# A one-sequence-per-core transformer layer: earlier loads, the embedding sum ahead of the convolution weights, and v/o low parts in turn

## The chip, the cores and the metric

The kernel runs on the 8 cores of one Trainium2 chip. The time is that of the slowest core in device microseconds; the kernel before takes 91.55 us (median of 3 runs). Each core works on one of 8 sequences and shares no data with the others.

## The reference

The input is 8 sequences of 512 token numbers. Three parts follow each other, each added to what goes in:

```python
x = emb_table[sequences] * sqrt(128) + positional_encoding(512, 128)   # 512 x 128 per sequence
x = transpose(x)                                  # 128 channels x 512 positions
xc = causal_conv(x, conv_w, taps=3) + conv_b      # 128 x 512
y0 = concat(x,  einsum('jt,jk->kt', softmax(x,  over channels), spos0))   # 256 x 512
y1 = concat(xc, einsum('jt,jk->kt', softmax(xc, over channels), spos1))   # 256 x 512
h = concat(y0, y1)                                # 512 rows x 512 columns
n = layernorm(h)
h = h + n + causal_attention(layernorm(n) * gamma + beta, qkv) @ o_proj   # one head of 512
h = h + int8_ffn(h, weight, bias)                 # rounds to 255 levels, integer product, rescales
```

The softmax in the first part runs over the 128 channels of one position; its product with spos is the "ext" half of y0 and of y1. The kernel makes its products in split form: an operand is written as a high part (rounded to fp32r) and a low part (what is left), and a product is the sum of high by high, high by low, and low by high.

## The kernel before

Each core holds its whole sequence. The rows of h lie as four tiles of 128 x 512: tile 0 is the transposed embedding x, tile 1 its ext half, tile 2 the convolution, tile 3 the convolution's ext half. Query and key weights are multiplied into one 512 x 512 matrix ("qk"), value and output weights into another ("vo"). Both products are made in the kernel, while the embedding part waits for its data: four chunks c of 128 rows, three split terms each, four column tiles j. Chunk by chunk, ACT rounds the raw weights to the high part and DVE or POOL subtracts it from the raw weights for the low part.

Five engines run in parallel, each through its own list of instructions, in the order in which its block ends (lines 419 and following for POOL, 578 for ACT, 866 for PE, 1186 for DVE, and lines 274 to 299 for SP, which only issues DMAs). Semaphores alone tie them together, and an engine that waits holds up all that stands behind in its list. No scheduler reorders anything.

The front part, up to about 30 us, does this:

- SP issues the loads of the qk weights' chunks 0 to 2 (raw_qk), of the token numbers (idx, L275), of the positions (pos_sb, L280), of the convolution weights (L281, L282) and of the two spos matrices (spos_f, L283). Then it waits at L284 for `gathered[2]`, the third gather, and issues by `pair` (L272) the load of chunk 3 of the qk weights and those of the four chunks of the v/o weights (raw_vo), 512 KB each.
- POOL builds constants and then gathers the embedding rows: four indirect DMAs of 128 rows (L323), tile xs, each of which writes descriptors first; between the first and the second it issues a memset (`issued`, L327). It then makes the tile tok_h (L338), the low part of q's chunk 3 (L332), four low parts of the v weights (L344), and the constants of the layernorm (L358 to L368). The DMAs of POOL go through the queue q0, those of SP through q1, both on the same 16 DMA engines.
- DVE makes the low parts of qk chunks 0 to 2 (L930), for the first q part of which it waits for the memset `issued`; then the parts of the convolution weights (L942 and L930, tile conv_lo), then xs = gathered rows x sqrt(128) + positions in four pieces (L972), the maximum of xs (L975), softmax (L984, L986), and low parts of v/o weights (L930, tile wvo_lo) among the statistics of h (L1000, L1004).
- ACT makes high parts (copy, L455), the exponentials of the softmax (L469), and the convolution with its bias, tile h (L486).
- PE makes qk products (L716), the transposes of xs (L665), the convolution (L684), transposes of the softmax (L673) and of the convolution (L700), the ext products (L648), the first half of vo (tiles 0 and 1 of each chunk, L743), then the second half among the transposes of the normalised h (tiles z, L755).

All later work (the products with z, scores, softmax, the output of the attention, the quantised product) is in order behind this and is not changed.

Lines on which the change rests:

```python
            sp.wait_ge(gathered[2], 16)
            pair(raw_qk, wqk, 3, qk_loaded)
            for c in range(NT):
                pair(raw_vo, wvo, c, vo_loaded)
```

Of the kernel before, what the change touches and what calls it, by code (L numbers as in the profile page):

```python
# [24 lines left out]
P = 128  # L25
T = 512
E = 128
NT = T // P
# [22 lines left out]
def cols(i, n=1):  # L51
    return slice(i * P, (i + n) * P)
# [6 lines left out]
def program(nc, x_idx, emb, pos, conv_w, conv_b, spos, wqk, wvo, gamma, beta, ffn_w, ffn_b, out):  # L59
    with ExitStack() as ctx:  # L60
# [8 lines left out]
        issued = sb("issued", [P, 1])  # L69
# [98 lines left out]
        q1_loaded = sem("q1_loaded")  # L168
        qk_loaded = [sem(f"qk_loaded{c}") for c in range(NT)]
# [8 lines left out]
        gather_issued = sem("gather_issued")  # L178
# [3 lines left out]
        wq_late_lo_ready = sem("wq_late_lo_ready")  # L182
# [86 lines left out]
        @block.sync  # L269
        def _(sp):  # L270
            def pair(dst, src, c, loaded):
                sp.dma_start(dst[:, c, :, :], src[c * P:(c + 1) * P, :, :]).then_inc(loaded[c], 16)  # L272

            sp.dma_start(raw_qk[:, 0, 0, :], wqk[0:P, 0, :]).then_inc(q0_loaded, 16)
            sp.dma_start(idx[:, :], x_idx).then_inc(idx_loaded, 16)  # L275
            sp.dma_start(raw_qk[:, 1, 0, :], wqk[P:2 * P, 0, :]).then_inc(q1_loaded, 16)
            sp.dma_start(raw_qk[:, 1, 1, :], wqk[P:2 * P, 1, :]).then_inc(qk_loaded[1], 16)
            for a in range(2):
                sp.dma_start(raw_qk[:, 2, a, :], wqk[2 * P:3 * P, a, :]).then_inc(qk_loaded[2], 16)
# [11 lines left out]
            sp.wait_ge(wq_late_lo_ready, 1)  # L291
# [12 lines left out]
        def _(pool):  # L304
# [24 lines left out]
            def wq_late_lo_part(c):  # L329

                pool.wait_ge(wqk_hi_ready, c + 1)
                pool.tensor_tensor(wqk_lo[:, c, 0, :], raw_qk[:, c, 0, :], wqk_hi[:, c, 0, :].bitcast(F32),  # L332
                                   ALU.subtract).then_inc(wq_late_lo_ready, 1)

            def tok_h():

                pool.wait_ge(x_lo_ready, 1)
                pool.tensor_tensor(h[:, 0, :], x_hi[:, PAD:].bitcast(F32), x_lo[:, PAD:].bitcast(F32), ALU.add)\  # L338
                    .then_inc(h_ready[0], 1)
# [113 lines left out]
        def _(act):  # L453
# [3 lines left out]
            def weight_hi(raw, hi, c, loaded, ready):  # L457
                act.wait_ge(loaded[c], 2 * 16 if loaded is qk_loaded and c == 2 else 16)
                copy(hi[:, c, :, :], raw[:, c, :, :]).then_inc(ready, 1)

            def wq_hi(c, loaded):

                act.wait_ge(loaded, 16)
                copy(wqk_hi[:, c, 0, :], raw_qk[:, c, 0, :]).then_inc(wqk_hi_ready, 1)

# [7 lines left out]
            def tok_x():  # L473

                act.wait_ge(x_ps, 1)
                copy(x_hi[:, PAD:], x_bank[:, :]).then_inc(x_hi_ready, 1)

# [165 lines left out]
        def _(pe):  # L643
# [32 lines left out]
            def tok_conv():  # L676
                pe.wait_ge(small_split, 4)
                pe.wait_ge(x_hi_ready, 1)
                for n, w in enumerate((conv_hi, conv_lo, conv_hi)):
                    if n == 2:  # L680
# [21 lines left out]

            def qk_terms(c, terms):

                for n in terms:
# [7 lines left out]
                    if n == 0 and c != 2:  # L713
                        pe.wait_ge(wk_hi_ready, (1, 2, 2, 3)[c])
# [4 lines left out]
            def qk_last(tiles):  # L719

                c = NT - 1
                pe.wait_ge(wq_late_lo_ready, 1)
# [4 lines left out]
            def vo_chunk(pair, c):  # L727

                if pair == 0:
                    pe.wait_ge(wvo_hi_ready, c + 1)  # L730
                tiles = (2 * pair, 2 * pair + 1)
                order = [(n, j) for n in range(3) for j in tiles]
                if c == NT - 1:
                    order.sort(key=lambda nj: nj[1])
                for k, (n, j) in enumerate(order):
                    l, r = ((wvo_hi, wvo_hi), (wvo_hi, wvo_lo), (wvo_lo, wvo_hi))[n]
                    if pair == 0 and n == 1:
                        pe.wait_ge(wo_lo_ready, c + 1)
                    if pair == 0 and n == 2:
                        pe.wait_ge(wvo_lo_ready, c + 1)  # L740
                    if pair == 1 and c == 0 and n == 0:
                        pe.wait_ge(qk_lo_ready, QK_ORDER.index(j) + 1)
# [130 lines left out]
            qk_terms(2, (2,))  # L873
            tok_conv()
            tok_sel(0)
# [4 lines left out]
            vo_chunk(0, 0)  # L880
            vo_chunk(0, 1)
            tok_sel(1)
            vo_chunk(0, 2)
            vo_chunk(0, 3)
            tok_ext(1)
            vo_chunk(1, 0)
            z_t(0)
            vo_chunk(1, 1)
            z_t(1)
            vo_chunk(1, 2)  # L890
            z_t(2)
            vo_chunk(1, 3)
# [35 lines left out]
        def _(dve):  # L928
# [26 lines left out]
            def wk_lo_part(c):  # L955
                dve.wait_ge(*((wqk_hi_ready, 3) if c == 2 else (wk_hi_ready, (1, 2, 2, 3)[c])))
# [9 lines left out]

            def tok_xs():
# [6 lines left out]
                dve.wait_ge(xs_ready, NT)  # L974
                dve.tensor_reduce(nmx[:, 0, :], xs[:, :, :], AX_X, ALU.max, negate=True).then_inc(tok_max, 1)  # L975
# [214 lines left out]
            dve.wait_ge(gather_issued, 1)  # L1190
# [15 lines left out]
            wo_lo_part(0)  # L1206
            h_statistics(1, 0)
            h_means(1, 0)
            h_statistics(2, 2)
# [3 lines left out]
            h_statistics(3, 1)  # L1213
            wo_lo_part(3)
            tok_sel_lo(1)
            h_means(3, 1)
            h_means(3, 2)
            qk_lo_part(0)
            qk_lo_part(1)
# [122 lines left out]
```

## Time and profile before

| what | us |
|---|---|
| median of 3 runs (lowest 91.45, highest 92.09) | 91.55 |
| the profiled execution, whole | 90.51 |
| its span on the slowest core (core 7), first to last instruction | 88.7 |
| spans of the eight cores | 87.1 to 88.7 |
| busy on core 7: PE | 80.7 |
| busy on core 7: DVE | 65.9 |
| busy on core 7: POOL | 46.2 |
| busy on core 7: ACT | 42.4 |

The profiled execution is one of several and the median is made over others, so the two times differ. The rest of the profiled execution, 90.51 less 88.7, lies ahead of the first instruction and behind the last. PE is busy for 91% of the span, but of this the first part is the products that wait for weights and embeddings, and there it stands still at times; behind about 30 us it works nearly without a break.

### The profile page before, as it was taken

How to read it: one execution, taken by the hardware profiler on the slowest of the kernel's cores; microseconds unless marked ns; L12 is line 12 of the kernel's file. 1: busy time of each engine (PE TensorE's matmuls, PEld its weight loads, DVE VectorE, ACT ScalarE, POOL GpSimd, SP SyncE). 2: the span in 40 equal slices, each digit the busy share in tenths (PEclk: the TensorE clock that was granted, in tenths of full speed). 3: DMA queues.
4: the chain of work that ended last, by engine and by line, in shares of the span. 5: the costliest groups of instructions: out<-in, count | busy, mean ns of one | idle time of the engine just before them, and what ended most of it. 6: DMA issues, size and time to landing. Idle time of an engine off the chain costs nothing.

```text
span 88.7 us, 1328 instructions; the slowest of 8 cores (87.1 to 88.7 us)
## 1 busy us (share of the span) xinstructions
PE 80.7 (91%) x452; PEld 64.7 (73%) x452; DVE 65.9 (74%) x127; ACT 42.4 (48%) x93; POOL 46.2 (52%) x73
## 2 busy tenths in 40 slices
PE   5999698999999799999999999999999999998710
PEld 5974575758876478887799989889999867854500
DVE  0243739589999978999999399889657737889860
ACT  4212040857899527976092202341368548558200
POOL 5057800138739878869600800069963602677860
PEclk9999999999999999999999999999999999999998
DMA  1997942999997200000000000000000000030035
GB/s 36 296 131 213 313 106 39 292 231 273 317 335 210 87 0 4 0 0 7 7 0 0 0 0 0 0 0 7 0 0 0 0 0 0 0 118 0 0 144 211
DMA packets 4502, 7.49 MB, mean 84 GB/s; under 512 B 976, under 2 KB 2000, under 8 KB 4496
## 3 DMA queue, kind: packets, MB, share of 16 engines
q1 hardware_dynamic: 3936, 6.63, 27.1%
q10 hardware_dynamic: 432, 0.52, 1.6%
q0 software_dynamic: 128, 0.26, 1.3%
q8 instruction: 3, 0.05, 0.2%
q14 instruction: 3, 0.02, 0.1%
HBM read 6.36 MB, written 1.05 MB: 84 GB/s over the span
## 4 chain that ended last, share of the span: by engine, by line
PE 58%; DMA 18%; ACT 6%; POOL 5%; issue 5%; DVE 2%; SPq 1%; DVEq 0%; POOLq 0%
PE acc L648 13%; PE acc L766 13%; DMA raw_vo<-in_wvo 9%; PE acc L743 6%; DMA xs<-in_emb,idx 6%; PE tr L792 6%; DMA idx<-in_x_idx 4%; PE acc L863 3%; PE tok L792 3%; POOL wvo_lo L344 3%; PE acc L819 3%; PE acc L811 3%; PE acc L812 3%; ACT wvo_hi L455 2%; POOL xs L323 2%
## 5 line engine op out<-in xcount | busy, mean ns | idle before, releaser
L455 ACT ACTIVATE wqk_hi<-acc 128x512 fp32r<-128x512 f32 x8 | 4.8, 598 | 12.8 <-PE acc L766 6.4
L648 PE MATMUL acc<-zt_hi,qk_hi 128*128 128x256 f32 x32 | 9.1, 285 | 0.0
L648 PE MATMUL acc<-zt_hi,qk_lo 128*128 128x256 f32 x32 | 9.0, 280 | 0.0
L648 PE MATMUL acc<-zt_lo,qk_hi 128*128 128x256 f32 x32 | 9.0, 280 | 0.0
L930 DVE TENSOR_TENSOR wqk_lo<-acc,wqk_hi 128x512 fp32r<-128x512 f32 x8 | 5.4, 680 | 2.9 <-ACT wqk_hi L455 2.8
L344 POOL TENSOR_TENSOR wvo_lo<-raw_vo,wvo_hi 128x512 fp32r<-128x512 f32 x4 | 6.1, 1531 | 2.1 <-ACT wvo_hi L455 2.1
L930 DVE TENSOR_TENSOR wqk_lo<-raw_qk,wqk_hi 128x512 fp32r<-128x512 f32 x7 | 4.7, 690 | 3.2 <-ACT wqk_hi L455 1.6
L323 POOL DMA_INDIRECT xs<-in_emb,idx x4 | 4.8, 1206 | 3.8 <-DMA idx<-in_x_idx 3.1
L384 POOL TENSOR_SCALAR raw_qk<-raw_qk 128x512 f32<-128x512 f32 x4 | 3.1, 774 | 7.1 <-issue 7.1
L510 ACT ACTIVATE zt<-tok,bet,gam 128x128 f32<-128x128 f32 x16 | 6.0, 470 | 1.2 <-PE tok L755 1.2
L455 ACT ACTIVATE wqk_hi<-raw_qk 128x512 fp32r<-128x512 f32 (+1 forms) x4 | 2.9, 737 | 7.7 <-DMA raw_qk<-in_wqk 7.7
L766 PE MATMUL acc<-vo_hi,zt_hi 128*128 128x512 f32 x16 | 6.4, 402 | 0.0
L766 PE MATMUL acc<-vo_hi,zt_lo 128*128 128x512 f32 x16 | 6.3, 395 | 0.0
L766 PE MATMUL acc<-vo_lo,zt_hi 128*128 128x512 f32 x16 | 6.3, 394 | 0.0
L716 PE MATMUL acc<-wqk_hi 128*128 128x512 f32 x16 | 5.3, 460 | 0.9 <-DVE wqk_hi L953 0.9
L648 PEld LDWEIGHTS acc<-zt_lo,qk_hi 128*128 128x128 f32 x32 | 6.0, 188 | 0.0
L648 PEld LDWEIGHTS acc<-zt_hi,qk_hi 128*128 128x128 f32 x32 | 6.0, 188 | 0.0
L648 PEld LDWEIGHTS acc<-zt_hi,qk_lo 128*128 128x128 f32 x32 | 6.0, 188 | 0.0
L393 POOL TENSOR_SCALAR fsm<-fsm 128x1 f32<-128x1 f32 x4 | 1.0, 252 | 8.4 <-ACT h L546 8.0
L404 POOL TENSOR_TENSOR raw_qk<-raw_qk,fb_bc 128x512 f32<-128x512 f32 x4 | 5.1, 1282 | 0.4 <-DVE raw_vo L1073 0.4
L379 POOL PARTITION_ALL_REDUCE ws_bc<-ex x1 | 2.0, 1954 | 5.7 <-issue 5.7
L716 PEld LDWEIGHTS acc<-wqk_hi 128*128 128x128 f32 x16 | 3.2, 221 | 2.3 <-issue 1.3
(187 smaller groups left out, 247.7 us busy)
## 6 DMA issues: line engine op xcount, KB each, us to landing
raw_vo<-in_wvo SPq DMA_DIRECT2D x4, 512.0 KB, 9.0
raw_qk<-in_wqk SPq DMA_DIRECT2D x5, 256.0 KB, 6.3
raw_qk<-in_ffn_w SPq DMA_DIRECT2D x1, 1024.0 KB, 8.3
out<-raw_vo SPq DMA_DIRECT2D x3, 256.0 KB, 2.1
raw_qk<-in_wqk SPq DMA_DIRECT2D x1, 512.0 KB, 5.1
raw_qk<-in_wqk ACTq DMA_DIRECT2D x1, 256.0 KB, 3.5
pos_sb<-in_pos SPq DMA_DIRECT2D x1, 256.0 KB, 8.6
fb_bc<-in_ffn_b SPq DMA_DIRECT2D x1, 256.0 KB, 8.5
```

Of the source, the lines that this page charges most:

```text
L323: pool.indirect_dma_start(xs[:, j, :], None, emb, bass.IndirectOffsetOnAxis(ap=idx[:, j:j + 1].bitcast(U32), axis=0)).then_inc(gathered[j] ...
L344: pool.tensor_tensor(wvo_lo[:, c, a, :], raw_vo[:, c, a, :], wvo_hi[:, c, a, :].bitcast(F32), ALU.subtract).then_inc(wvo_lo_ready, 1)
L384: pool.tensor_scalar(raw_f[:, c, :], raw_f[:, c, :], 1.0, ROUND, ALU.mult, ALU.add)\
L404: pool.tensor_tensor(h2b[:, i, :], h2[:, i, :], fb_bc[:, :], ALU.add).then_inc(h2b_ready, 1)
L455: return act.activation(dst, src, ACT.Copy, **kw)
L510: ins = act.activation(zt[:, i % 2, c, :], z_bank[i % 2][:, cols(c)], ACT.Identity, bias=bet[:, c:c + 1], scale=gam[:, c:c + 1])
L648: ins = pe.matmul(out_ap, l, r, start=(n == 0), stop=(n == len(terms) - 1))
L716: pe.matmul(acc[j][:, :], l[:, c, 0, cols(j)], r[:, c, 1, :], start=(c == 0 and n == 0), stop=False)
L743: ins = pe.matmul(vo_bank[j][:, :], l[:, c, 0, cols(j)], r[:, c, 1, :], start=(c == 0 and n == 0), stop=(c == NT - 1 and n == 2))
L766: ins = pe.matmul(acc[i % 2][:, :], l[:, c, cols(i)], r[:, c, :], start=(c == 0 and n == 0), stop=(c == NT - 1 and n == 2))
L792: pe.matmul(s_bank[i][:, 0:w], l[:, c, cols(i)], r[:, c, 0:w], start=(c == 0 and t == 0), stop=False)
L930: return dve.tensor_tensor(dst, full, hi.bitcast(F32), ALU.subtract)
```

## The change

Six edits, all in the front part:

1. DVE makes the low part of chunk 0's q weights at once; the memset on POOL and its semaphore go.
2. The q half of chunk 2 gets a semaphore of its own, ACT rounds the two halves in two copies, and DVE takes the q half first.
3. On DVE, xs and its maximum stand ahead of the parts of the convolution weights; the parts of spos, the first statistics and the first v/o low part move; the low part of q's chunk 3 comes from POOL to DVE, and tile tok_h goes from POOL to ACT, as a copy behind the exponentials.
4. On PE, three tiles of chunk 2's third term stand ahead of the convolution and the fourth behind it; the convolution's first term waits for the high parts of its weights alone.
5. POOL's low part of v's chunk c waits until DVE has made o's low part of the same chunk; PE takes the terms of neighbouring chunks in turns in the first half of vo.
6. SP's wait ahead of the fourth qk chunk's load (and so of the four v/o loads behind it) is for the positions (`pos_loaded`) and no longer for the third gather.

```diff
-            sp.wait_ge(gathered[2], 16)
+            sp.wait_ge(pos_loaded, 16)
             pair(raw_qk, wqk, 3, qk_loaded)
...
-                    if j == 0:
-                        pool.memset(issued[:, :], 0.0).then_inc(gather_issued, 1)
...
-            def wvo_lo_part(c, a):
-
-                pool.wait_ge(wvo_hi_ready, c + 1)
-                pool.tensor_tensor(wvo_lo[:, c, a, :], raw_vo[:, c, a, :], wvo_hi[:, c, a, :].bitcast(F32),
+            def wv_lo_part(c):
+
+                pool.wait_ge(wo_lo_ready, c + 1)
+                pool.tensor_tensor(wvo_lo[:, c, 0, :], raw_vo[:, c, 0, :], wvo_hi[:, c, 0, :].bitcast(F32),
...
-            pool.wait_ge(xs_ready, NT)
-            tok_h()
-            wq_late_lo_part(3)
-            wvo_lo_part(0, 0)
-            wvo_lo_part(1, 0)
-            wvo_lo_part(2, 0)
-            wvo_lo_part(3, 0)
+            for c in range(NT):
+                wv_lo_part(c)
...
-            weight_hi(raw_qk, wqk_hi, 2, qk_loaded, wqk_hi_ready)
+            wq_hi(2, q2_loaded)
+            wk2_hi()
             tok_x()
             tok_exp_rows(0, xs)
+            act.wait_ge(x_lo_ready, 1)
+            tok_h()
...
             tok_x()
-            qk_terms(2, (2,))
+            qk_third(2, range(NT - 1))
             tok_conv()
+            qk_third(2, (NT - 1,))
...
-            dve.wait_ge(gather_issued, 1)
             wq_lo_part(0)
...
+            wq_lo_part(2)
             wk_lo_part(2)
-            wq_lo_part(2)
+            tok_xs()
+            tok_x_max()
             conv_parts()
-            tok_xs()
             tok_x_lo()
+            spos_parts()
             tok_softmax(0)
+            h_statistics(1, 0)
             wk_hi(3)
             wk_lo_part(3)
-            spos_parts()
+            wq_lo_part(3)
             tok_sel_lo(0)
+            wo_lo_part(0)
             tok_conv_max()
-            wo_lo_part(0)
-            h_statistics(1, 0)
+            h_statistics(2, 2)
             h_means(1, 0)
-            h_statistics(2, 2)
             wo_lo_part(1)
```

On SP, behind the loads of the front part, the list reads before (raw_qk with 128x1024 is the fourth qk chunk's load, raw_vo the four v/o loads):

```order
L280 DMA pos_sb<-in_pos 128x4x128
L281 DMA conv_f<-in_conv_w 128x384
L282 DMA conv_bias<-in_conv_b 128x1
L283 DMA spos_f<-in_spos 128x256
L272 DMA raw_qk<-in_wqk 128x1024 [waits gathered2]
L272 DMA raw_vo<-in_wvo 128x1024 x4
```

and after, in the same place:

```order
L279 DMA pos_sb<-in_pos 128x4x128
L280 DMA conv_f<-in_conv_w 128x384
L281 DMA conv_bias<-in_conv_b 128x1
L282 DMA spos_f<-in_spos 128x256
L271 DMA raw_qk<-in_wqk 128x1024 [waits pos_loaded]
L271 DMA raw_vo<-in_wvo 128x1024 x4
```

The order is the same; what the fourth chunk's load waits for is another, and the four v/o loads behind it wait with it.

On POOL, from the gathers to the first constants of the layernorm, before (xs are the gathers, wvo_lo the low parts of the v weights, ln the constants):

```order
L323 DMA xs<-in_emb,idx 128x128 [waits idx_loaded]
L327 MEMSET issued 128x1
L323 DMA xs<-in_emb,idx 128x128 [waits idx_loaded] x3
L338 TENSOR_TENSOR h<-x_hi,x_lo 128x512 [waits x_lo_ready,xs_ready]
L332 TENSOR_TENSOR wqk_lo<-raw_qk,wqk_hi 128x512 [waits wqk_hi_ready]
L344 TENSOR_TENSOR wvo_lo<-raw_vo,wvo_hi 128x512 [waits wvo_hi_ready] x4
L358 TENSOR_SCALAR ln<-mv_h 128x1 [waits h_moments]
```

and after, with one row more on each side:

```order
L316 AFFINE_SELECT mask_f<-mask_f 128x128
L322 DMA xs<-in_emb,idx 128x128 [waits idx_loaded] x4
L329 TENSOR_TENSOR wvo_lo<-raw_vo,wvo_hi 128x512 [waits wo_lo_ready] x4
L343 TENSOR_SCALAR ln<-mv_h 128x1 [waits h_moments]
L345 TENSOR_TENSOR ln<-ln,minus_half 128x1 [waits ln_step]
```

The memset, tok_h and q's low part are gone from POOL, and the four low parts that stay wait for DVE and no longer for ACT alone.

On DVE, from the last weight parts ahead of xs to the low part of x, before (conv_hi and conv_lo are the convolution weights, nmx the negated maximum):

```order
L930 TENSOR_TENSOR wqk_lo<-raw_qk,wqk_hi 128x512 [waits wqk_hi_ready] x3
L942 CAST conv_hi<-conv_f 128x384 [waits conv_loaded]
L930 TENSOR_TENSOR conv_lo<-conv_f,conv_hi 128x384 [waits small_split]
L972 SCALAR_TENSOR_TENSOR xs<-xs,pos_sb 128x128 [waits gathered0,pos_loaded]
L972 SCALAR_TENSOR_TENSOR xs<-xs,pos_sb 128x128 [waits gathered1]
L972 SCALAR_TENSOR_TENSOR xs<-xs,pos_sb 128x128 [waits gathered2]
L972 SCALAR_TENSOR_TENSOR xs<-xs,pos_sb 128x128 [waits gathered3]
L975 TENSOR_REDUCE nmx<-xs 128x4 [waits xs_ready]
L930 TENSOR_TENSOR x_lo<-tr,x_hi 128x512 [waits x_hi_ready]
```

and after:

```order
L942 TENSOR_TENSOR wqk_lo<-raw_qk,wqk_hi 128x512 [waits wk2_hi_ready]
L988 SCALAR_TENSOR_TENSOR xs<-xs,pos_sb 128x128 [waits gathered0,pos_loaded]
L988 SCALAR_TENSOR_TENSOR xs<-xs,pos_sb 128x128 [waits gathered1]
L988 SCALAR_TENSOR_TENSOR xs<-xs,pos_sb 128x128 [waits gathered2]
L988 SCALAR_TENSOR_TENSOR xs<-xs,pos_sb 128x128 [waits gathered3]
L981 TENSOR_REDUCE nmx<-xs 128x4 [waits xs_ready]
L954 CAST conv_hi<-conv_f 128x384 [waits conv_loaded]
L942 TENSOR_TENSOR conv_lo<-conv_f,conv_hi 128x384 [waits small_split]
L942 TENSOR_TENSOR x_lo<-tr,x_hi 128x512 [waits x_hi_ready]
```

The two convolution parts went from ahead of xs to behind its maximum.

## Rows read from the trace of the kernel before

**Rows 1.** The spans of two of the eight cores, with the clock.

```profile
core 4: 87.9 us, clock 0.993
...
core 7: 88.7 us, clock 0.996
```

**Rows 2.** The chain of waits, core 7: start us, us, what.

```profile
14.46 8.05 DMA raw_vo<-in_wvo
...
28.26 1.75 POOL wvo_lo L344
30.05 1.19 PE tr L743 x4
```

**Rows 3.** Groups by shape, DVE, core 7: busy us, mean ns, idle before.

```profile
L930 DVE TENSOR_TENSOR wqk_lo<-raw_qk,wqk_hi 128x512 fp32r<-128x512 f32 x7 | 4.7, 690 | 3.2 <-ACT wqk_hi L455 1.6 <-POOL issued L327 1.4
L930 DVE TENSOR_TENSOR wvo_lo<-raw_vo,wvo_hi 128x512 fp32r<-128x512 f32 x4 | 4.2, 1043 | 0.0
```

**Rows 4.** Groups of POOL, core 7.

```profile
L344 POOL TENSOR_TENSOR wvo_lo<-raw_vo,wvo_hi 128x512 fp32r<-128x512 f32 x4 | 6.1, 1531 | 2.1 <-ACT wvo_hi L455 2.1
...
L338 POOL TENSOR_TENSOR h<-x_hi,x_lo 128x512 f32<-128x512 f32 x1 | 1.3, 1292 | 6.3 <-DVE x_lo L930 6.3
```

**Rows 5.** Timeline of SP's queue, core 4: start us, us, engine, line, what.

```profile
3.53 0.50 SPq L280 DMA_DIRECT2D pos_sb<-in_pos  x1
...
5.75 1.69 SPq L283 DMA_DIRECT2D spos_f<-in_spos  x1
12.69 0.33 SPq L272 DMA_DIRECT2D raw_qk<-in_wqk  x1
13.06 2.04 SPq L272 DMA_DIRECT2D raw_vo<-in_wvo  x4
```

**Rows 6.** Timeline of POOL, core 4: the first and the last of four gathers.

```profile
6.53 1.29 POOL L323 DMA_INDIRECT xs<-in_emb,idx  x1 [4.24 <-DMA idx<-in_x_idx]
...
11.47 1.28 POOL L323 DMA_INDIRECT xs<-in_emb,idx  x1 [0.30 <-issue]
```

**Rows 7.** DMA issues, core 4, by windows of issue (3.5:3.6, 5.7:6.5, 6.5:6.6, 11.5:12.2, 12.6:12.8, 13.5:13.7), us to landing.

```profile
pos_sb<-in_pos SPq DMA_DIRECT2D x1, 256.0 KB, 7.5
...
spos_f<-in_spos SPq DMA_DIRECT2D x1, 128.0 KB, 6.2
...
xs<-in_emb,idx POOLq DMA_INDIRECT x1, 5.7
...
xs<-in_emb,idx POOLq DMA_INDIRECT x1, 3.4
...
raw_qk<-in_wqk SPq DMA_DIRECT2D x1, 512.0 KB, 4.1
...
raw_vo<-in_wvo SPq DMA_DIRECT2D x1, 512.0 KB, 6.9
```

**Rows 8.** DMA queues, core 4: windows 7.85:9.75 (two rows), 12.75:13.4, 13.4:13.7, 13.7:14.0 (packets, MB, share).

```profile
DMA packets 697, 0.63 MB, mean 333 GB/s; under 512 B 58, under 2 KB 536, under 8 KB 697
...
q1 hardware_dynamic: 697, 0.63, 100.9%
...
DMA packets 0, 0.00 MB, mean 0 GB/s; under 512 B 0, under 2 KB 0, under 8 KB 0
...
q0 software_dynamic: 19, 0.06, 116.6%
...
q1 hardware_dynamic: 19, 0.08, 103.7%
```

**Rows 9.** The chain of waits, core 4, up to 40 us.

```profile
11.47 3.37 DMA xs<-in_emb,idx
...
28.89 1.43 PE tr L743 x5
```

**Rows 10.** Timelines of DVE and PE, core 4.

```profile
12.44 0.48 DVE L942 CAST conv_hi<-conv_f 128x384 fp32r<-128x384 f32 x1
...
15.18 0.69 DVE L975 TENSOR_REDUCE nmx<-xs 128x4 f32<-128x512 f32 x1
...
16.31 0.94 PE L684 MATMUL tok<-x_hi,conv_hi 128*128 128x512 f32 x3
```

More of the change, by code:

```diff
@@ L68, in program @@
         idx = sb("idx", [P, NT], I32)
-        issued = sb("issued", [P, 1])
         pos_sb = sb("pos_sb", [P, NT, E])
@@ L168, in program @@
         q1_loaded = sem("q1_loaded")
+        q2_loaded = sem("q2_loaded")
         qk_loaded = [sem(f"qk_loaded{c}") for c in range(NT)]
@@ L177, in program @@
         wk_hi_ready = sem("wk_hi_ready")
-        gather_issued = sem("gather_issued")
+        wk2_hi_ready = sem("wk2_hi_ready")
         wqk_hi_ready = sem("wqk_hi_ready")
@@ L181, in program @@
         wq_lo_ready = sem("wq_lo_ready")
-        wq_late_lo_ready = sem("wq_late_lo_ready")
         wvo_hi_ready = sem("wvo_hi_ready")
@@ L277, in _ @@
             sp.dma_start(raw_qk[:, 1, 1, :], wqk[P:2 * P, 1, :]).then_inc(qk_loaded[1], 16)
-            for a in range(2):
-                sp.dma_start(raw_qk[:, 2, a, :], wqk[2 * P:3 * P, a, :]).then_inc(qk_loaded[2], 16)
+            sp.dma_start(raw_qk[:, 2, 0, :], wqk[2 * P:3 * P, 0, :]).then_inc(q2_loaded, 16)
+            sp.dma_start(raw_qk[:, 2, 1, :], wqk[2 * P:3 * P, 1, :]).then_inc(qk_loaded[2], 16)
             sp.dma_start(pos_sb[:, :, :], pos.rearrange("(j p) e -> p j e", p=P)).then_inc(pos_loaded, 16)
@@ L290, in _ @@
             sp.wait_ge(wk_lo_ready, NT)
-            sp.wait_ge(wq_late_lo_ready, 1)
+            sp.wait_ge(wq_lo_ready, NT)
             sp.dma_start(raw_f[:, :, :], ffn_w.rearrange("(c p) n -> p c n", p=P)).then_inc(fw_loaded, 16)
@@ L457, in weight_hi @@
             def weight_hi(raw, hi, c, loaded, ready):
-                act.wait_ge(loaded[c], 2 * 16 if loaded is qk_loaded and c == 2 else 16)
+                act.wait_ge(loaded[c], 16)
                 copy(hi[:, c, :, :], raw[:, c, :, :]).then_inc(ready, 1)
@@ L464, in wq_hi, with wk2_hi @@
                 copy(wqk_hi[:, c, 0, :], raw_qk[:, c, 0, :]).then_inc(wqk_hi_ready, 1)
+            def wk2_hi():
+                act.wait_ge(qk_loaded[2], 16)
+                copy(wqk_hi[:, 2, 1, :], raw_qk[:, 2, 1, :]).then_inc(wk2_hi_ready, 1)
             def tok_exp_rows(n, src):
@@ L476, in tok_x, with tok_h @@
                 copy(x_hi[:, PAD:], x_bank[:, :]).then_inc(x_hi_ready, 1)
+            def tok_h():
+                copy(h[:, 0, :], x_bank[:, :]).then_inc(h_ready[0], 1)
             def tok_sel(n):
@@ L676, in tok_conv @@
             def tok_conv():
-                pe.wait_ge(small_split, 4)
+                pe.wait_ge(small_split, 3)
                 pe.wait_ge(x_hi_ready, 1)
                 for n, w in enumerate((conv_hi, conv_lo, conv_hi)):
+                    if n == 1:
+                        pe.wait_ge(small_split, 4)
                     if n == 2:
@@ L701, in tok_conv_t, with qk_third @@
                 ins.then_inc(conv_t_ps, 1)
+            def qk_third(c, tiles):
+                pe.wait_ge(wq_lo_ready, c + 1)
+                for j in tiles:
+                    pe.matmul(acc[j][:, :], wqk_lo[:, c, 0, cols(j)], wqk_hi[:, c, 1, :], start=False, stop=False)
             def qk_terms(c, terms):
@@ L712, in qk_terms @@
                         pe.wait_ge(wq_lo_ready, c + 1)
-                    if n == 0 and c != 2:
-                        pe.wait_ge(wk_hi_ready, (1, 2, 2, 3)[c])
+                    if n == 0:
+                        pe.wait_ge(*((wk2_hi_ready, 1) if c == 2 else (wk_hi_ready, (1, 2, 2, 3)[c])))
                     for j in range(NT):
@@ L721, in qk_last @@
                 c = NT - 1
-                pe.wait_ge(wq_late_lo_ready, 1)
+                pe.wait_ge(wq_lo_ready, NT)
                 for j in tiles:
@@ L725, in qk_last, with vo_first, vo_chunk @@
                       .then_inc(qk_ps, 1)
[L727 to L731, printed above, removed]
+            def vo_first(c, term):
+                pe.wait_ge(*((wvo_hi_ready, c + 1), (wo_lo_ready, c + 1), (wvo_lo_ready, c + 1))[term])
+                l, r = ((wvo_hi, wvo_hi), (wvo_hi, wvo_lo), (wvo_lo, wvo_hi))[term]
+                for j in range(2):
+                    ins = pe.matmul(vo_bank[j][:, :], l[:, c, 0, cols(j)], r[:, c, 1, :],
+                                    start=(c == 0 and term == 0), stop=(c == NT - 1 and term == 2))
+                    if c == NT - 1 and term == 2:
+                        ins.then_inc(vo_ps, 1)
+            def vo_chunk(c):
+                tiles = (2, 3)
                 order = [(n, j) for n in range(3) for j in tiles]
-                if c == NT - 1:
+                if c in (0, NT - 1):
                     order.sort(key=lambda nj: nj[1])
@@ L736, in vo_chunk @@
                     l, r = ((wvo_hi, wvo_hi), (wvo_hi, wvo_lo), (wvo_lo, wvo_hi))[n]
[L737 to L741, printed above, removed]
+                    if c == 0 and n == 0:
                         pe.wait_ge(qk_lo_ready, QK_ORDER.index(j) + 1)
@@ L879, in _ @@
             qk_last(QK_ORDER)
-            vo_chunk(0, 0)
-            vo_chunk(0, 1)
-            tok_sel(1)
-            vo_chunk(0, 2)
-            vo_chunk(0, 3)
+            vo_first(0, 0)
+            vo_first(0, 1)
+            vo_first(1, 0)
+            vo_first(0, 2)
+            vo_first(1, 1)
+            tok_sel(1)
+            vo_first(1, 2)
+            vo_first(2, 0)
+            vo_first(2, 1)
+            vo_first(3, 0)
+            vo_first(2, 2)
             tok_ext(1)
-            vo_chunk(1, 0)
+            vo_first(3, 1)
+            vo_first(3, 2)
+            vo_chunk(0)
             z_t(0)
-            vo_chunk(1, 1)
+            vo_chunk(1)
             z_t(1)
-            vo_chunk(1, 2)
+            vo_chunk(2)
             z_t(2)
-            vo_chunk(1, 3)
+            vo_chunk(3)
             v_tile(0)
@@ L955, in wk_lo_part @@
             def wk_lo_part(c):
-                dve.wait_ge(*((wqk_hi_ready, 3) if c == 2 else (wk_hi_ready, (1, 2, 2, 3)[c])))
+                dve.wait_ge(*((wk2_hi_ready, 1) if c == 2 else (wk_hi_ready, (1, 2, 2, 3)[c])))
                 sub(wqk_lo[:, c, 1, :], raw_qk[:, c, 1, :], wqk_hi[:, c, 1, :]).then_inc(wk_lo_ready, 1)
@@ L965, in wo_lo_part, with tok_x_max @@
                 sub(wvo_lo[:, c, 1, :], raw_vo[:, c, 1, :], wvo_hi[:, c, 1, :]).then_inc(wo_lo_ready, 1)
+            def tok_x_max():
+                dve.wait_ge(xs_ready, NT)
+                dve.tensor_reduce(nmx[:, 0, :], xs[:, :, :], AX_X, ALU.max, negate=True).then_inc(tok_max, 1)
             def tok_xs():
@@ L973, in tok_xs @@
                                              op0=ALU.mult, op1=ALU.add).then_inc(xs_ready, 1)
-                dve.wait_ge(xs_ready, NT)
-                dve.tensor_reduce(nmx[:, 0, :], xs[:, :, :], AX_X, ALU.max, negate=True).then_inc(tok_max, 1)
             def tok_conv_max():
@@ L1213, in _ @@
             h_statistics(3, 1)
+            tok_sel_lo(1)
             wo_lo_part(3)
-            tok_sel_lo(1)
+            qk_lo_part(0)
+            qk_lo_part(1)
             h_means(3, 1)
             h_means(3, 2)
-            qk_lo_part(0)
-            qk_lo_part(1)
             normalise(0)
```

8 lines of the change are left out of this document (removed).

## The prediction

> **What bounds the kernel now.** I read the spans of the cores first: the slowest, core 7, takes 88.7 us and core 4 takes 87.9, so a core that comes 0.8 later than now already sets the time [rows 1]. Then the chain of waits of core 7, from the end back: between 14.46 and 30 us it goes through a load of v/o weights (8.05 us) and ends that stage on POOL, whose last low part of v/o weights (1.75 us) releases PE at 30.05 [rows 2]. From there PE is busy nearly without a break. So the end is set by how early the front part, up to about 30 us, is through. Then the groups by shape, for the stalls and prices that the change speaks of [rows 3, 4]. Then core 4, which differs: its chain runs through the last of POOL's four gathers, 3.37 us from 11.47, and from there through transposes, convolution and DVE's split work to PE's v/o products at 28.89, with pauses of at most 0.1 us [rows 9]. On this core a later gather is a later end, one for one. Last, core 4's SP and POOL rows and its DMA queues, because the change lets 2.5 MB of loads start earlier [rows 5 to 8].
>
> **The change, part by part.** The sum is made on the profiled execution: 88.7 span and 1.81 around it, 90.51 us. The median of the runs shown is 91.55, 1.04 above it; I carry differences of spans over to that median.
>
> *First q low part at once.* DVE's wait of 1.4 us for POOL's memset goes [rows 3], with the memset itself. On cores where it sat, DVE then works beside gather 0 and not beside gather 1; gathers took 1.28 and 1.29 us in the rows that I show [rows 6], and I take the four together as unchanged. DVE waits next for the chunk-1 and chunk-2 loads, so nothing reaches the end: 0. If the gathers are not neutral, the bound is the stall's size, -1.4 to +1.4 on the gathers' end, of which I take the middle.
>
> *xs ahead of the convolution weights.* On core 4 xs is late because of the gather and not because of the convolution parts, so nothing is gained there. The parts now follow xs and its maximum: the maximum runs from 15.18 for 0.69, the conversion then takes 0.48 and ends at 16.35, level with PE's first convolution product at 16.31 [rows 10]. So about 0 there, and +0.1 at the worst. On cores whose gathers are all there in time, up to the whole of the two parts is won.
>
> *Second chunk's q part by itself, tok_h on ACT, third q low part on DVE.* ACT's one copy becomes two; PE stands still ahead of the transposes anyway, waiting for xs, and this hides the second copy. On POOL the tok_h sum (1.29) goes [rows 4]; it stood ahead of nothing that ends late, as POOL then waited for ACT's v/o copies. 0 for both; without that cover a copy more on ACT would cost one wait of PE, under 1 us.
>
> *v/o low parts in turn.* POOL now starts each low part after DVE's of the same chunk. Beside each other they took 1.04 on DVE and 1.53 on POOL in the mean, and a POOL sum of the same shape took 1.29 elsewhere [rows 3, 4]: POOL gains up to 4 x 0.24 = 1.0 us and DVE more, against a wait of POOL for DVE at every chunk. Behind POOL's waiting instruction stand the layernorm constants, and DVE's z and PE's transposes behind these. Between -1.6 (all that the earlier loads give, below) and 0 on core 7; I take -1.1 and so 87.6 for that core. Core 4 decides whatever I take here.
>
> *The load that waits for the positions only.* Before, SP held the fourth chunk's load (512 KB) and the four v/o loads until gather 2 had landed: on core 4 they were issued at 12.69 and from 13.06 on [rows 5]. The positions land at 3.53 + 7.5 = 11.03 there [rows 5, 7]. So the five are issued 1.64 earlier, at 11.05 and from 11.42 on, some 0.5 apart (four in 2.04 [rows 5]): 11.4, 11.9, 12.4, 13.0. Gather 3's descriptors are only written at 11.47 + 1.28 = 12.75 [rows 6]. Before, it was ahead of, or level with, the first of these loads. Now three to four loads are ahead of it.
>
> What that costs hangs on how the engines serve two queues. Gather 0 of core 4 shows it: its descriptors were there at 6.53 + 1.29 = 7.82, but from 7.85 to 9.75 the engines moved 697 packets of SP's queue, at 100.9% busy, and none of POOL's [rows 6, 8]. It landed after 5.7 us, at 12.2, just behind spos (issued 5.75, 6.2 to landing: 11.95), which was issued ahead of it [rows 5, 7]. Gather 3, with nothing ahead, took 3.4 [rows 7], and its packets moved 0.7 after its descriptors were written: none from 12.75 to 13.4, 19 from 13.4 to 13.7 [rows 8]. I read this as service by order of arrival. SP's first load, issued at 12.69, moved 1.0 later, from 13.7 [rows 5, 8]. So the data of the loads come up at 12.05, 12.4, 12.9, 13.4, and gather 3's at 13.45: three loads stand ahead of it, the fourth is a tie.
>
> Before, the first of the five landed at 12.69 + 4.1 = 16.8 and the third, issued in the 0.2 us from 13.5 on, at about 13.55 + 6.9 = 20.45 [rows 5, 7], so 1.83 apiece. With 1.64 off: 15.15, 17.0 (between them) and 18.8. Gather 3 lands its own 0.3 us of packets later [rows 8], at 19.1 and not at 11.47 + 3.4 = 14.85: +4.25. Bounds: 0 (no delay) to the tie lost, one load more, +6.1. I take the row that it is nearest to, order of arrival with three ahead: core 4 ends at 87.9 + 4.25 = 92.15, which is 3.45 over 88.7. The other parts give core 4 nothing back, since its chain begins with the gather and PE, DVE and ACT all stand behind xs in their orders.
>
> The Trainium skill has a rule that speaks against this price: DMA: Bandwidth & Descriptors, section Queues, rings and completion order, says that each DMA engine takes its queue rows in turn, a packet at a time. By that rule gather 3 waits for no more than a packet, core 4 stays near 87.9, and the time comes out at 90.8 (the first rival). The 697 packets that went ahead of gather 0 do not agree with it.
>
> **Sum.** Core 4 sets the time: 91.55 + 3.45 = 95.0 us.
>
> **Rivals.** (1) *The gathers are not held up.* If SP's and POOL's queues share the engines in turn, gather 3 lands at 14.85 as before; core 4 stays at 87.9, core 7 falls to about 87.6, and core 4 sets the time: 91.55 - 0.8 = 90.75, not slower. If core 4's gather also comes a little earlier, the limit is core 7, 91.55 - 1.1 = 90.45. For it: on core 4 gather 3 and the first load came up level, and nobody lost much. Against it: gather 0's 1.9 us without a packet. It decides as long as gather 3 is under 0.8 us later. (2) *Only one load ahead.* If gather 3 is in place at 12.4 or earlier, only the fourth chunk's load precedes it: landing 15.15 + 0.3 = 15.45, +0.6, core 4 at 88.5, and the time is 91.35: the same. It also is what happens in executions in which the token indices of every core land early, since the gathers follow them. (3) *The turn on POOL eats the early loads.* Then core 7 stays at 88.7 and, with (1), the time stays at 91.55. For it: POOL's four sums and the layernorm constants are one queue. Against it: POOL's mean of 1.53 against 1.29. (4) *Two loads ahead*, still slower: 17.0 + 0.3 = 17.3, +2.45, core 4 at 90.35, time 93.2. With four ahead, +6.1: core 4 at 94.0, time 96.85.
>
> **How the numbers follow.** A measurement of this kernel tells changes of about 1% from none: 90.63 and 92.47 here. Order of arrival with two to four loads ahead gets 0.67, and is slower (own range 93.0 to 96.9; with three ahead 95.0). Rival 1 gets 0.20: faster by over 1% in 0.14, which is its better form, and the same in 0.06. Rivals 2 and 3 get 0.13, both the same. So faster 0.14, same 0.19, slower 0.67. The range reaches from rival 1's usual form to the tie: 90.7 to 96.8.
>
> **What would show it.** On the slowest core of the changed profile, gather 3 takes from issue to landing over 5 us, where it took 3.4; in the 2 us behind its descriptors SP's queue moves packets and POOL's none; PE stands still ahead of its transposes of xs until the gather has landed; and the chain of waits goes through POOL's gather or xs. DVE's wait for POOL's memset is gone, and its v/o low parts take near 0.7 us, the size of its other sums of this shape [rows 3]. The prediction is wrong if gather 3 lands about as before with loads in flight ahead of it, or if the slowest core is one whose gathers came first.

## The result and the profile after

The changed kernel takes 96.43 us (median of 4 runs, 96.27 to 97.54) beside 91.50 for the kernel before: a ratio of 1.065, with a 95% interval of 1.058 to 1.072. The forecast of slower holds, and the time of 95.0 was too low: forecast were 3.45 us more than before, measured are 4.9 by the medians and more by the ratio. The profiled execution takes 96.44, with 94.6 on its slowest core. Ratios leave out runs that count as slow (one die longer than the other at a lower clock); as a late gather also lowers one core's clock, some late runs count so (96.27 here, and all five of the one-line version below, whose ratio is of three of them), and ratios of late versions can come out a little off.

The spans, with the mean granted clock, answer to [rows 1]:

```profile
core 0: 87.5 us, clock 0.989
core 1: 94.6 us, clock 0.959
...
core 5: 91.4 us, clock 0.976
...
core 7: 88.4 us, clock 1.000
```

The time is now that of the latest of a few cores, with the others near where they were: two cores are over 91 here, three to five in the other runs, and which ones changes (6 and 2 at 95.7 and 94.0 in another). Core 4, on which the prediction's sum was made, is not the slow one: its last gather took 3.6 us. Low clock and long span go together. The chain of waits of core 1 answers to [rows 9]; columns are start, us and what:

```profile
11.10 8.12 DMA xs<-in_emb,idx
19.59 0.47 PE tr L656
20.06 1.28 PE acc L700 x3
21.34 3.85 PE tok L677 x9
...
44.67 5.59 PE acc L769 x24
```

The last gather takes 8.12 us from issue to landing, where it took 3.37. It lands at 19.22; PE's transposes of xs follow at once, and then the convolution takes 3.85. The next view is PE's timeline on core 1, the first two groups of the convolution, and behind it the same on core 0, whose gather came in time:

```profile
21.14 1.48 PE L677 MATMUL tok<-x_hi,conv_hi 128*128 128x512 f32 x3
22.42 1.48 PE L677 MATMUL tok<-x_hi,conv_lo 128*128 128x512 f32 x3
```

```profile
15.67 0.95 PE L677 MATMUL tok<-x_hi,conv_hi 128*128 128x512 f32 x3
16.45 0.86 PE L677 MATMUL tok<-x_hi,conv_lo 128*128 128x512 f32 x3
```

The same products take 1.48 on the late core and 0.86 to 0.95 on the other, 0.94 before [rows 10]. The windows of core 1 say why (us, PE busy, granted clock, DMA share, GB/s):

```profile
10.00:13.40 3.40, 3.40 (x17) 1.00 0.92 213
13.40:19.40 6.00, 0.64 (x4) 0.94 0.98 273
19.40:21.00 1.60, 1.41 (x4) 0.50 1.06 351
21.00:25.20 4.20, 4.20 (x11) 0.50 0.14 37
25.20:27.00 1.80, 1.80 (x11) 0.91 0.03 9
```

PE had almost nothing to do from 13.4 to 19.4. When xs was there, it started at a granted clock of 0.50, the lower of its two levels (1.2 of 2.4 GHz), and stayed there through the convolution, although it was busy without a break from 21.0 on.

The four gathers that decide stand in one execution, with different numbers of loads ahead. Timelines of POOL and SP, cores 0, 6, 5 and 1 in this order, the gather first (SP's x3 and x4 start some 0.45 apart):

```profile
10.14 0.94 POOL L322 DMA_INDIRECT xs<-in_emb,idx  x1 [0.30 <-issue]
11.23 0.33 SPq L271 DMA_DIRECT2D raw_qk<-in_wqk  x1
...
11.16 0.94 POOL L322 DMA_INDIRECT xs<-in_emb,idx  x1 [0.30 <-issue]
11.36 0.33 SPq L271 DMA_DIRECT2D raw_qk<-in_wqk  x1
11.73 1.39 SPq L271 DMA_DIRECT2D raw_vo<-in_wvo  x3
...
11.14 0.96 POOL L322 DMA_INDIRECT xs<-in_emb,idx  x1 [0.27 <-issue]
10.96 0.33 SPq L271 DMA_DIRECT2D raw_qk<-in_wqk  x1
11.33 1.65 SPq L271 DMA_DIRECT2D raw_vo<-in_wvo  x3
...
11.10 1.21 POOL L322 DMA_INDIRECT xs<-in_emb,idx  x1 [0.27 <-issue]
10.86 0.33 SPq L271 DMA_DIRECT2D raw_qk<-in_wqk  x1
11.23 1.94 SPq L271 DMA_DIRECT2D raw_vo<-in_wvo  x4
```

and the DMA issues of these cores (the last gather of cores 0, 6, 5 and 1, then core 1's first v/o load), us to landing last:

```profile
xs<-in_emb,idx POOLq DMA_INDIRECT x1, 3.2
...
xs<-in_emb,idx POOLq DMA_INDIRECT x1, 4.6
...
xs<-in_emb,idx POOLq DMA_INDIRECT x1, 5.6
...
xs<-in_emb,idx POOLq DMA_INDIRECT x1, 8.1
...
raw_vo<-in_wvo SPq DMA_DIRECT2D x1, 512.0 KB, 6.0
```

On core 0 the first load is issued 0.15 behind the gather's descriptors (10.14 + 0.94 = 11.08): 3.2 us. On core 6 the loads are issued 0.7 and 0.4 ahead of them (12.10): 4.6. On core 5 three are, by 1.1, 0.8 and 0.3: 5.6. On core 1 the first is ahead by 1.45, the others by 1.1, 0.6 and 0.2: 8.1. On these four, the earlier the loads against the descriptors, the later the gather. Core 1's gather came 2.0 behind the first v/o load (11.23 + 6.0 = 17.2), and about 0.7 ahead of the second (issued near 11.68, some 8.2 to landing), so two loads were served ahead of it. On core 5 it was one of three: the first load landed at 15.2 (4.2 us), and the gather's packets came between 15.0 and 16.5. On core 6 it was neither of two: the packets came from 14.0 on, and the first load landed at 14.9 (3.5 us). So the number of loads issued ahead is not the number served ahead. For the engines' side, core 1's queues from 14 to 17:

```profile
DMA packets 191, 0.69 MB, mean 229 GB/s; under 512 B 23, under 2 KB 23, under 8 KB 191
## 3 DMA queue, kind: packets, MB, share of 16 engines
q1 hardware_dynamic: 191, 0.69, 97.6%
```

Descriptors had been written at 12.31, and for three microseconds SP's queue alone moves, as in [rows 8]. The rule of the Trainium skill that each engine takes its queue rows in turn, a packet at a time (DMA: Bandwidth & Descriptors, section Queues, rings and completion order), is not what this window shows: 191 packets moved and none of the gather's. When the gather's packets came, from 17.0 to 18.5, both queues moved (30 packets of POOL's, 102 of SP's). Whether the engines had the gather's descriptors at hand between 14 and 17 the trace does not show; so that the loads hold the gather up is seen here, and by what way is not.

### The profile page after: what moved, and what is told of

Read it like the earlier page. It is cut to its first block, busy times and chain, and to the rows that moved or that the text cites. A ratio compares the mean times of both kernels' runs of the same rounds, so it can differ in the third digit from the quotient of the medians.

```text
span 94.6 us, 1327 instructions; the slowest of 8 cores (87.5 to 94.6 us)
## 1 busy us (share of the span) xinstructions
PE 81.5 (86%) x452; PEld 66.6 (70%) x452; DVE 64.1 (68%) x128; ACT 43.1 (46%) x95; POOL 42.4 (45%) x70
## 4 chain that ended last, share of the span: by engine, by line
PE 55%; DMA 13%; POOL 8%; ACT 7%; issue 7%; DVE 5%; SPq 0%; DVEq 0%; POOLq 0%; ACTq 0%
PE acc L639 12%; PE acc L769 12%; DMA xs<-in_emb,idx 9%; PE tr L795 5%; DMA idx<-in_x_idx 5%; PE tok L677 4%; PE acc L866 3%; PE acc L746 3%; PE tok L795 3%; POOL wvo_lo L329 3%; POOL xs L322 2%; PE acc L822 2%; PE acc L814 2%; PE acc L815 2%; ACT wvo_hi L435 2%
## 5 line engine op out<-in xcount | busy, mean ns | idle before, releaser
L329 POOL TENSOR_TENSOR wvo_lo<-raw_vo,wvo_hi 128x512 fp32r<-128x512 f32 x4 | 5.2, 1294 | 18.9 <-DVE wvo_lo L942 18.9
L942 DVE TENSOR_TENSOR wqk_lo<-raw_qk,wqk_hi 128x512 fp32r<-128x512 f32 x8 | 5.4, 690 | 3.1 <-ACT wqk_hi L435 2.9
L656 PE MATMUL tr<-ident,xs 128*128 128x128 f32 x4 | 1.2, 336 | 5.6 <-DVE xs L988 5.5
L988 DVE SCALAR_TENSOR_TENSOR xs<-xs,pos_sb 128x128 f32<-128x128 f32 x4 | 1.2, 292 | 6.9 <-DMA xs<-in_emb,idx 5.9
L435 ACT ACTIVATE wqk_hi<-raw_qk 128x512 fp32r<-128x512 f32 x5 | 3.2, 632 | 5.8 <-DMA raw_qk<-in_wqk 5.5
L715 PE MATMUL acc<-wqk_hi 128*128 128x512 f32 x16 | 4.5, 403 | 1.1 <-ACT wqk_hi L435 1.1
L656 PEld LDWEIGHTS tr<-ident,xs 128*128 128x128 f32 x4 | 0.6, 150 | 6.1 <-DVE xs L988 6.0
```

What stands on the lines that cost most here:

```text
L329: pool.tensor_tensor(wvo_lo[:, c, 0, :], raw_vo[:, c, 0, :], wvo_hi[:, c, 0, :].bitcast(F32), ALU.subtract).then_inc(wvo_lo_ready, 1)
L435: return act.activation(dst, src, ACT.Copy, **kw)
L715: pe.matmul(acc[j][:, :], l[:, c, 0, cols(j)], r[:, c, 1, :], start=(c == 0 and n == 0), stop=False)
L942: return dve.tensor_tensor(dst, full, hi.bitcast(F32), ALU.subtract)
```

## The experiments

**Which edit costs the time.** The changed kernel with the old wait, and the kernel before with the new one:

```diff
-            sp.wait_ge(pos_loaded, 16)
+            sp.wait_ge(gathered[2], 16)
             pair(raw_qk, wqk, 3, qk_loaded)
```

> The changed kernel with one line put back: SP holds the fourth qk chunk's load and the four v/o loads until the third gather has landed, as before; the other five edits stay. Theory (loads issued ahead of the last gather's descriptors are served ahead of it, and PE's clock falls in the idle time that follows): the last gather takes under 4 us from issue to landing on every core, no core has a granted clock under 0.98, the spans lie within 87 to 89, and the time is 90 to 92 us. Rival (one of the other edits, the order of xs or the turn of the v/o low parts, costs the time): it stays above 95 us.

> The kernel before with that line alone changed: the loads wait for the positions. Theory: as slow as the whole change, 95 to 98 us, with one to three cores of spans above 92 and clocks under 0.98, whose last gather takes over 5 us. Rival (the other edits cost the time): 90 to 92 us.

With the old wait the time is 91.9 beside 92.05 before, ratio 1.000 (0.995 to 1.004). The one line alone, in the kernel before, gives 97.14 beside 92.05, ratio 1.057 (1.052 to 1.063; its five executions took 93.8 to 104.7). So the one line is the whole loss, and the rival is out. With the old wait the last gather takes 3.0 to 3.7 us on all cores; with the one line alone it takes 6.7 to 8.9 on cores 0, 3, 4 and 6, whose spans are 92.4 to 95.3, so four cores are late and not one to three. Of what was expected of the old wait, the spans missed: they reach 90.3 and not 89. And the other five edits, together, are worth nothing that can be measured.

**By dose.** The same wait, but only the first one or two loads ahead of the last gather, and none:

```diff
             sp.wait_ge(pos_loaded, 16)
             pair(raw_qk, wqk, 3, qk_loaded)
+            sp.wait_ge(gathered[3], 16)
             for c in range(NT):
                 pair(raw_vo, wvo, c, vo_loaded)
```

With two loads, the second wait stands behind the first v/o load; with none, `gathered[3]` stands in place of `pos_loaded`.

> The changed kernel, with the five loads waiting for the fourth gather, so that none can be ahead of any gather. Theory: the gather takes under 4 us everywhere, the loads start up to 1.5 us later than with the wait for the third, and the time is within 1 us of that version, 90 to 92.5. Rival: above 95.

> The changed kernel, with only the fourth qk chunk's load waiting for the positions and the four v/o loads for the fourth gather: at most one load of 512 KB can be ahead of the last gather. Theory, by dose: the last gather of a late core takes 4 to 5.5 us and not 8, PE's idle time ahead of xs is under 3 us, and the time is 91.5 to 93.5. If the loads only share the engines with the gather, or if it is not the loads, there is no such step between this run and the whole change.

> The changed kernel, with the fourth qk chunk's load and the first v/o load waiting for the positions, the other three for the fourth gather: at most two loads of 512 KB can be ahead of the last gather. In the changed kernel's profile the last gather of core 1 landed 2.0 us behind the first v/o load and ahead of the second, so two loads were ahead there too. Theory, by dose: between the run with one load ahead (93.2) and the whole change (96.4), 94 to 96.5, with a last gather of up to 7.5 us on a late core and clocks under 0.98 there. If the loads only share the engines with the gather, no step against the run with one load.

None: 92.63 beside 92.05, just over the 92.5 expected, ratio 1.005 (1.000 to 1.009), with last gathers of 2.6 to 3.9. One: 93.21 beside 92.05, +1.2 by the medians, ratio 1.003 (0.996 to 1.010). Two: 93.54 beside 90.72, +2.8, ratio 1.024 (1.018 to 1.030). All: +4.9, ratio 1.065. The time of 93.54 is just under the 94 expected of two; that chip was faster. With one load the last gathers take 4.0 to 5.5 on the eight cores; two of these (0 and 5), from the DMA issues:

```profile
xs<-in_emb,idx POOLq DMA_INDIRECT x1, 5.0
...
xs<-in_emb,idx POOLq DMA_INDIRECT x1, 5.5
```

With each further load the latest gather is later (3.9, 5.5, 6.3 and 8.1 us), and the medians follow; the step in time from none to one is within the noise of the ratios. Even turns of the two queues would not depend so on how many loads are ahead. But order is not all of it: in the version with one load, cores 1, 2 and 7 issued it 0.6, 0.1 and 1.0 us behind the gather's descriptors, so that none was ahead, and these gathers still took 4.3, 5.1 and 4.9. And in the one-line version core 6's first load was only 0.9 ahead, and its gather took the longest of all, 8.9.

**What the clock adds.** The changed kernel with products on PE ahead of the transposes of xs, whose results are not used, 22 of them and then 14:

```diff
             pe.wait_ge(consts, 9)
+            for _ in range(22):
+                pe.matmul(tr[1][:, :], wqk_hi[:, 0, 0, 0:P], wqk_hi[:, 0, 1, :], start=True, stop=True)
             tok_x()
```

> The changed kernel with 22 products of 512 columns more on PE, ahead of the transposes of xs, into a bank that is free there; their results are not used. At full clock they take 22 x 0.23 = 5.1 us, about the idle time of a late core, so they delay every core whose gather is in time (to spans of 91 to 93), and a late core hardly. Theory (the fallen clock costs a late core 2.5 to 3 us: from 19.4 to 25.2 its clock was 0.50): a late core's convolution takes 0.86 to 0.95 for three products and not 1.48, no core stands under 0.98, and the time falls, by 1 to 3 us, to 93.5 to 95.5, though work was added. Rival (the gather's delay is the whole price, the clock is hidden): 96.4 or more.

> The changed kernel with 14 products of 512 columns more on PE ahead of the transposes of xs (their results are not used), 14 x 0.23 = 3.2 us, where 22 of them held every core to transposes at 18 to 19.9. Theory (a late gather costs a core its delay and, on top, about 2 us by the clock that falls in the idle time; from the end of the last transpose of xs to the first attention product it was 24.6 at the fallen clock and 22.6 at the full one): cores in time have their transposes at 16 to 18 and stay at spans under 91.5, a late core keeps its clock over 0.98 where its remaining idle time is short, and the time is 1 to 2.5 us under the whole change beside it. Rival (the delay alone): level with the whole change, or above it.

> The whole change again, unedited, as the scale for the run beside it on the same chip: 4.5 to 6.5 us over the kernel before. A late core's last gather takes over 5 us, its clock stands under 0.98, and its convolution's products take 1.48 for three where those of the other cores take 0.86 to 0.95.

With 22 products: 95.9 beside 90.72, ratio 1.059 (1.054 to 1.063), between what the theory and the rival expected. Every clock stood at 0.985 or more in the profiled execution and a late core's convolution products took 0.86 to 0.94, but the products held all cores nearly as late as the late one (transposes at 18.1 to 19.8), and the time did not fall as expected. What the run does give is the way of a core from its transposes of xs to its first attention product at full clock. The chain of waits of core 2 there:

```profile
19.88 0.45 PE tr L656 x4
...
42.91 1.16 PE acc L769 x5
```

and the same point of the kernel before, core 4, whose transposes ended at 15.53 (PE acc L766 is that product):

```profile
37.88 5.60 PE acc L766 x24
```

From the end of the transposes it is 42.91 - 20.33 = 22.6 with the products, 37.88 - 15.53 = 22.35 before, and 44.67 - 20.06 = 24.6 on core 1 of the changed kernel, whose clock stood at 0.50: 2.0 to 2.3 us more. With 14 products the medians are level, 96.1 and 96.18 beside 90.75, and the ratios 1.039 (1.029 to 1.049) and 1.049 (1.041 to 1.057) overlap; in the profiled execution a late core's clock still fell. So the times of these two runs don't decide. The cores of the profiled execution with 14 products do. Chains of waits of core 0, which was late at full clock, and of core 3, whose PE stood idle for 2.68 us ahead of its last transpose and then was granted 0.50 from 21 to 24:

```profile
18.58 0.45 PE tr L656 x4
41.61 5.59 PE acc L769 x24
...
19.76 0.33 PE tr L656
44.21 5.59 PE acc L769 x24
```

From the end of the transposes to the first attention product it is 41.61 - 19.03 = 22.6 on core 0 and on all others but core 3, wherever between 17.5 and 19.0 their transposes ended, and 44.21 - 20.09 = 24.1 on core 3. So lateness alone does not lengthen this way, and the fallen clock does: by 1.5 us here, and by 2.0 on core 1 of the changed kernel, whose cores 0, 2 and 4, at full clock, also take 22.6.

**Where the other edits' gain went.** The profile of the version with the old wait offered a story: the turn on POOL. Its slowest core, 6, by the chain of waits:

```profile
14.66 8.17 DMA raw_vo<-in_wvo
...
27.55 1.29 POOL wvo_lo L329
28.84 1.81 issue
30.69 1.29 POOL wvo_lo L329
```

POOL's fourth low part ends at 31.98 and not at 30.0 [rows 2]; the 1.81 ahead of it is POOL's wait for DVE's low part of the same chunk. Two runs take this away: POOL behind ACT's high parts again, and DVE's last v/o low part ahead of the selection's:

```diff
-                pool.wait_ge(wo_lo_ready, c + 1)
+                pool.wait_ge(wvo_hi_ready, c + 1)
```

```diff
-            tok_sel_lo(1)
             wo_lo_part(3)
+            tok_sel_lo(1)
```

> The version with the wait for the third gather, and POOL's low parts of the v weights again behind ACT's high parts and not in turn with DVE's. That version came out level with the kernel before, and on its slowest core POOL's fourth low part started only at 30.69, behind DVE's low part, which stood behind the second selection's at 29.32. Theory (the turn took back what the other edits gave): POOL's last low part ends 1 us earlier, and the time is 0.5 to 1 us lower, 91.0 to 91.5 on this chip's scale of 92.05 before. Rival (two sums beside each other slow each other by as much): the same within 0.4 us.

> The version with the wait for the third gather, in turn, but with DVE's low part of the fourth o chunk ahead of that of the second selection, as in the kernel before. Theory: POOL's fourth low part then starts up to 1.2 us earlier (29.5 and not 30.7 on the slowest core), the selection's ext product 0.6 later, and the time falls by 0.3 to 1 us against 91.9. Rival (the v/o load's landing sets it): no change.

Both are level with the kernel before: 90.75 and 90.85 beside 90.72, ratios 1.001 (0.998 to 1.005) and 1.001 (0.997 to 1.005). The theory of the turn falls. Taken out of turn, the low parts slow each other again; groups by shape, DVE and then POOL of that run:

```profile
L942 DVE TENSOR_TENSOR wvo_lo<-raw_vo,wvo_hi 128x512 fp32r<-128x512 f32 x4 | 4.7, 1173 | 0.5 <-ACT wvo_hi L435 0.5
...
L329 POOL TENSOR_TENSOR wvo_lo<-raw_vo,wvo_hi 128x512 fp32r<-128x512 f32 x4 | 6.0, 1531 | 11.3 <-ACT wvo_hi L435 11.3
```

1173 and 1531 ns a piece, near the 1043 and 1531 of before [rows 3, 4]; in turn, in the whole change, they take 697 and 1294:

```profile
L942 DVE TENSOR_TENSOR wvo_lo<-raw_vo,wvo_hi 128x512 fp32r<-128x512 f32 x4 | 2.8, 697 | 0.7 <-ACT wvo_hi L435 0.5
...
L329 POOL TENSOR_TENSOR wvo_lo<-raw_vo,wvo_hi 128x512 fp32r<-128x512 f32 x4 | 5.2, 1294 | 18.9 <-DVE wvo_lo L942 18.9
```

The times are level all the same. POOL's idle time ahead of these sums is longer in turn, but 18.9 also holds the wait for the late gather; that the waits take back what the durations give is argued and not shown.

**Early loads behind the gather.** If order alone decides, the loads may start as soon as the last gather's descriptors are written. A memset behind the fourth gather on POOL tells SP so:

```diff
+                pool.memset(issued[:, :], 0.0).then_inc(last_issued, 1)
...
-            sp.wait_ge(pos_loaded, 16)
+            sp.wait_ge(last_issued, 1)
             pair(raw_qk, wqk, 3, qk_loaded)
```

> The changed kernel with another start for the five loads: SP waits for a memset that POOL does right behind the issue of the fourth gather, so the loads start once its descriptors are written (11.1 to 12.8 by the profiles so far) and not once the third gather has landed (12.7 to 13.7). Theory (order of arrival): a load issued behind the descriptors is behind the gather, so the last gather takes under 4 us on every core, no clock under 0.98, and the loads, 0.5 to 1.5 us earlier than with the third gather, bring the time 0.3 to 1 us under the kernel before. Rival (loads in flight slow the gather by their share of the engines, whatever the order): gathers of 5 us and more, time over 94 on the scale of 91.5 before.

> The same, with POOL's low parts of the v weights behind ACT's high parts and not in turn. Theory: level with the run in turn within 0.4 us, as the two versions with the wait for the third gather were (ratios 1.000 and 1.001); below the kernel before by 0.3 to 1 us. Rival (with the loads early, the turn becomes the bound): 0.5 us or more under the run in turn.

> The kernel before with only this start of the loads (a second memset on POOL, behind the fourth gather). Theory: the loads are the earlier part of the gain, so it is 0.2 to 0.8 us under the kernel before; what the runs beside it gain over this is the worth of the other edits once the loads are early (0 to 0.6 us). Rival (the front part is bound by the gathers and not by the loads): the same within 0.3 us.

The edit on the whole change gives a ratio of 1.007 (1.002 to 1.011), without the turn 1.008 (1.004 to 1.012), and on the kernel before 1.000 (0.997 to 1.003). No gain anywhere, and no version in this study beats the kernel before. The gathers came ahead of the loads, but late: 4.3 us on core 5 and 4.6 on core 7, two of the slowest, where under 4 was expected. Core 5, the queues from 13 to 14.4 and from 14.4 to 14.8:

```profile
DMA packets 3, 0.01 MB, mean 6 GB/s; under 512 B 1, under 2 KB 1, under 8 KB 3
...
q0 software_dynamic: 14, 0.06, 105.9%
```

Its descriptors were written at 12.48, and the load was issued at 12.62. The gather's packets moved at 14.4 to 14.8, 1.9 later and not 0.7, while the engines had nothing to do. So the loads cost the gather time there in another way than by the order on the engines; what this way is, no run here shows.

## Why the prediction was right on the way and wrong on the size

- *The load that waits for the positions only* is the change that counts: right, and shown by the pair of runs that put the line back and that make it alone.
- *Order of arrival*: that loads issued ahead make the gather late is shown by the doses, within one execution and over three kernels; strict order is not, since gathers with no load ahead also took 4.3 to 5.1 us. *Three loads ahead* was one too many: on core 1 two passed the gather in full, and it landed 2.0 behind the second. That the landing came out at 19.2, where 19.1 was forecast, is luck: one load fewer went ahead (1.6 us less than the 18.8 forecast for the third), and the gather then took 2.0 and not 0.3 to land. And it was core 1's gather and not core 4's.
- *The step that failed* is "on this core a later gather is a later end, one for one", and with it the sum 87.9 + 4.25 = 92.15. The idle time ahead of xs had no price but its own length. Core 1's 94.6 against that 92.15 is made up as follows: 0.1 for the gather's landing, 0.15 for the last transposes, 24.6 - 22.35 = 2.25 for the way from there to the first attention product, and -0.1 behind it (94.6 - 44.67 against 87.9 - 37.88). Of the 2.25, 2.0 is the half clock through the convolution; the other 0.25 is there at full clock too, where the changed kernel takes 22.6. The four make 2.4 of 2.45. Of it 1.0 does not show in the medians, because the profiled execution of before was itself 1.04 under its median, and the forecast was carried over to that median.
- *First q low part at once*: the wait went, and the four gathers together stay as they were, as forecast: the first takes 1.8 where it took 1.3, the others less, and the sum is 4.6 to 5.1 on the eight cores and was 4.6 to 5.3.
- *The turn of the low parts* took 697 and 1294 ns, near the sizes forecast. The 1.1 us that core 7 was to win by this and by the earlier loads did not come even where no gather was late (1.000): the third rival's outcome, but not by its mechanism, since the turn can be undone without any effect. Why these edits give nothing is not settled. With the old wait the two next slowest cores, 0 and 2 (90.2 and 89.9), have another chain than core 6: loads of qk weights and the products made of them (on core 2 at a granted clock of 0.50 from 12 to 14) hold PE until 17.1 and 16.9, and the transposes of xs, whose gathers landed at 15.4 and 13.9, stand behind. The last v/o load's path (14.66 + 8.17 = 22.83, and 14.46 + 8.05 = 22.51 before [rows 2]) did not move with the old wait; and where the loads were moved ahead, the gathers paid.
- *The convolution parts behind xs*, the two copies and tok_h cost nothing that shows, as forecast.

## What to carry to other kernels

A load that is started earlier is not free because its own data are wanted late: look at which small transfer of another queue is issued just behind it, and count the bytes that are ahead of that one; a load issued just behind it can cost too (4.3 to 5.1 us with none ahead). The risk is of the slowest core in each execution, so look at every core, and at the one whose small transfer came last. And price a long wait of PE at its length plus the half clock behind it: 0.8 to 2.0 us on the late cores here, and nothing on core 6 of the changed kernel, where the wait was 2.1 us and the convolution's products still took 0.94.

## What was not expected

- The idle 6 us of PE cost 2.0 us more behind them: the granted clock stood at 0.50 while PE worked nearly without a break from 19.4 to about 25. In the version with 14 products a late core, after some 2.7 us of idle time, started again at 19.8 at 1.00 and fell to 0.50 only near 21, while it worked.
- Two transfers of different queues that are issued within 0.15 us of each other were both late with idle engines: 1.9 from the gather's descriptors to its packets, against 0.7 [rows 8].
